# Moving the product of two convolution weight matrices into the first stage of a graph network kernel

**Profiler page.** The page is one execution under the profiler, slowest core; times in us unless marked ns, Lnnn a source line. Parts: engine busy times, 40 slices in busy tenths (PEclk is TensorE's granted clock), DMA queues, the critical chain, the costliest instruction groups (busy, mean ns, idle before and its releaser), DMA issues. The chain is left out here.

```text
span 6346.1 us, 70139 instructions
## 1 busy us (share of the span) xinstructions
PE 4242.2 (67%) x16383; PEld 3296.1 (52%) x16384; DVE 3314.0 (52%) x6625; ACT 642.9 (10%) x1568; POOL 4331.8 (68%) x4488
## 2 busy tenths in 40 slices
PE   0255555555655676556666666666789999999926
PEld 0134444334444455444444444445578888888825
DVE  4666555666665566566666666667721222222236
ACT  2000000000000010000000000000432222222214
POOL 6577777777777725777777777775047777777753
PEclk9977777888778788787787778778679999999968
DMA  3333333333333333333333333334442222222249
GB/s 113 118 109 102 103 103 105 103 104 104 103 108 108 105 90 106 105 105 105 105 105 105 105 105 105 105 105 120 137 124 60 59 75 67 59 67 72 62 171 356
DMA packets 361486, 677.25 MB, mean 107 GB/s; under 512 B 93644, under 2 KB 230611, under 8 KB 359872
## 3 DMA queue, kind: packets, MB, share of 16 engines
q0 software_dynamic: 193216, 430.42, 23.9%
q1 hardware_dynamic: 152298, 214.48, 10.0%
q10 hardware_dynamic: 15798, 30.41, 1.3%
HBM read 543.84 MB, written 132.75 MB: 107 GB/s over the span
## 5 line engine op out<-in xcount | busy, mean ns | idle before, releaser
L951 POOL DMA_INDIRECT v_got<-rows,gnn_idx x1568 | 1481.9, 945 | 631.5 <-issue 477.2
L951 POOL DMA_INDIRECT u_got<-rows,gnn_idx x1568 | 1517.2, 968 | 477.5 <-issue 477.5
L1366 PE MATMUL ps<-u_got,u_hot 128*128 x3328 | 1150.5, 507 | 834.9 <-issue 363.4
L1084 PE MATMUL ps<-v_got,v_hot 128*128 x3328 | 1138.8, 504 | 715.0 <-SPq L963 391.3
L1366 PEld LDWEIGHTS ps<-u_got,u_hot 128*128 128x128 f32 x3328 | 803.0, 252 | 1177.1 <-issue 1035.9
L1876 POOL DMA_INDIRECT a_got<-rows,ffn_idx x1122 | 1080.7, 963 | 342.0 <-issue 342.0
L1084 PEld LDWEIGHTS ps<-v_got,v_hot 128*128 128x128 f32 x3328 | 795.4, 250 | 986.8 <-issue 849.2
L1176 DVE TENSOR_TENSOR Z<-Z,ps 128x256 f32 x1664 | 698.6, 420 | 819.0 <-PE ps L1366 635.3
L1054 DVE TENSOR_TENSOR Z<-Z,ps 128x256 f32 x1664 | 698.9, 420 | 742.9 <-PE ps L1084 559.5
L1979 PE MATMUL ps<-a_xt,a_w 128*128 128x256 f32 x3136 | 703.6, 380 | 8.1 <-DMA a_b2r<-in_L_ffn_b 8.1
L1990 PE MATMUL ps<-a_w,a_hid 128*128 128x256 f32 x3136 | 700.8, 379 | 0.0
(11 more groups left out here) (402 smaller groups left out, 2860.0 us busy)
## 6 DMA issues: line engine op xcount, KB each, us to landing
made<-a_y SPq DMA_DIRECT2D x49, 1024.0 KB, 4.6
g_y<-made SPq DMA_DIRECT2D x49, 1024.0 KB, 14.0
u_got<-rows,gnn_idx POOLq DMA_INDIRECT x1568, 2.7
v_got<-rows,gnn_idx POOLq DMA_INDIRECT x1568, 2.7
a_got<-rows,ffn_idx POOLq DMA_INDIRECT x1122
places<-a_rows ACTq DMA_DIRECT2D x11, 1224.0 KB, 5.7
rows<-Z SPq DMA_DIRECT2D x7, 1792.0 KB, 12.2
rows<-Z SPq DMA_DIRECT2D x49, 256.0 KB, 2.2
```

Source lines behind the costliest of these rows:

```text
L951: nc.gpsimd.indirect_dma_start(out=got[:, g % SLOTS * QT + j, :], out_offset=None, in_=table, in_offset=bass.IndirectOffsetOnAxis(ap=idx[: ...
L1084: m = nc.tensor.matmul(part[:, s % 2, j, :], hot[:, s % 4, j, :], got[:, bass.ds(slots[j], 1), :], start=True, stop=True)
L1366: m = nc.tensor.matmul(part[:, k % 2, j, :], hot[:, k % 4, j, :], got[:, bass.ds(slots[j], 1), :], start=True, stop=True)
```

**Starting point.**

| what | value |
|---|---|
| device time, median of three | 6349.3 us |
| device time of the profiled execution | 6347.97 us |
| span of the profiled execution | 6346.1 us |
| PE (TensorE matmul) busy | 4242.2 us, 67% |
| DVE (VectorE) busy | 3314.0 us, 52% |
| ACT (ScalarE) busy | 642.9 us, 10% |
| POOL (GpSimd) busy | 4331.8 us, 68% |
| mean granted TensorE clock | 0.836 of full |

**Computes.**

```python
def gcn_conv(x, W, b, src, dst, num_nodes):
    loop = arange(num_nodes); src = concat([src, loop]); dst = concat([dst, loop])
    deg = segment_sum(ones_like(dst), dst); dinv = rsqrt(deg)
    norm = dinv[src] * dinv[dst]
    xw = x @ W
    return segment_sum(xw[src] * norm[:, None], dst) + b

h = gcn_conv(layernorm(x), W1, b1, src, dst, N)     # W1 is 256 x 512
h = gcn_conv(h, W2, b2, src, dst, N)                # W2 is 512 x 256
x = x + batch_norm(h, gamma, beta)
x = x + attention_gated_experts(layernorm(x))       # 4 experts, 4 heads; not touched by the change
```

**Patch.** The loads of W1, W2 and b1 go into `find_degrees`, on ScalarE's DMA queue behind the copies of the edge lists, into two arrays that are not in use yet there. TensorE transposes all eight blocks of W1 into two banks, ScalarE copies them out in one instruction, TensorE forms the product and the bias row, ScalarE copies those out, and one DMA stores the result (128 x 3 x 256) in `weights`, an array in device memory. All of this stands ahead of ScalarE's squaring of rows and of TensorE's last two matmuls of the stage. `between` loads `weights` with one DMA; its PE waits for the load behind the first transposes of Z, and its DVE behind the first two scalings.

```diff
 def find_degrees(...):
+        w1 = room[0][:, 0:KC * F].rearrange("p (k f) -> p k f", f=F)
+        w2 = room[1][:, 0:FC * D].bitcast(F32).rearrange("p (k d) -> p k d", d=D)
+        w1t, b12, folded = ...   # in the space of hot_lo, hot_w and fall
+        w1_turned = ps[:, 4:6, :].rearrange("p b (n q) -> p (b n) q", q=P)
+        product = ps[:, 6, :].rearrange("p (k d) -> p k d", d=D)
+        bias = ps[:, 7, :].rearrange("p (n d) -> p n d", d=D)
 scalar:
+                act.dma_start(w1[:, :, :], W1.rearrange("(k p) f -> p k f", p=P)).then_inc(s_w, 16)
+                act.dma_start(w2[:, :, :], W2.rearrange("(k p) f -> p k f", p=P)).then_inc(s_w, 16)
+                    act.dma_start(b1c[:, :], b1.rearrange("(k p) -> p k", p=P)).then_inc(s_w, 16)
+                act.wait_ge(s_wt, 1)
+                nc.scalar.copy(w1t[:, :, :], w1_turned).then_inc(s_w1t, 1)
+                act.wait_ge(s_wp, 1)
+                nc.scalar.copy(b12[0:1, :], bias[0:1, 0, :]).then_inc(s_b12, 1)
+                nc.scalar.copy(folded[:, 0:KC, :], product).then_inc(s_folded, 1)
+                act.wait_ge(s_bias, 1)
+                nc.scalar.copy(folded[:, KC, :], bias[:, 1, :]).then_inc(s_folded, 1)
+                act.wait_ge(s_folded, 2)
+                act.dma_start(weights, folded[:, :, :]).then_inc(s_kept, 16)
                 square_rows(nc, act, Z, junk, rstd, s_sub, s_each, s_sq)
                 act.wait_ge(s_rows, 64)
+                act.wait_ge(s_kept, 16)
 tensor:
+                pe.wait_ge(s_w, 48)
+                for f in range(FC):
+                    for k in range(KC):
+                        m = nc.tensor.transpose(w1_turned[:, f * KC + k, :], w1[:, k, f * P:(f + 1) * P], c["ident"][:, :])
+                m.then_inc(s_wt, 1)
+                for f in range(FC):
+                    nc.tensor.matmul(bias[0:1, 0, :], b1c[:, f:f + 1], w2[:, f, :], start=(f == 0), stop=(f == FC - 1))
+                pe.wait_ge(s_w1t, 1)
+                for k in range(KC):
+                    for f in range(FC):
+                        m = nc.tensor.matmul(product[:, k, :], w1t[:, f * KC + k, :], w2[:, f, :], ...)
+                m.then_inc(s_wp, 1)
+                pe.wait_ge(s_b12, 1)
+                nc.tensor.matmul(bias[:, 1, :], c["ones"][0:1, :], b12[0:1, :], start=True, stop=True).then_inc(s_bias, 1)
                 pe.wait_ge(s_first, 1)
 def between(...):
 sync:
-                sp.dma_start(w1[:, :, :], ...); sp.dma_start(w2[:, :, :], ...); sp.dma_start(b1c[:, :], ...)
+                sp.dma_start(folded[:, :, :], weights).then_inc(s_w, 16)
 tensor:
-                ... # 8 transposes, 8 + 4 + 1 matmuls, each copy waited for
                 turn(0, 0, True)
+                pe.wait_ge(s_w, 16)
                 pairs(pe, steps, product)
 vector:
-                ... # 8 copies of w1t, 2 of w12, 1 of b12, 1 of bias
                 scale(0, 0, True)
                 scale(1, 1, True)
-                dve.wait_ge(s_w12, KC + 2)
+                dve.wait_ge(s_w, 16)
                 pairs_but_last(dve, steps, finish)
```

More of the change, by code:

```diff
@@ L568, with find_degrees @@
 PIV_F = PIVOTS // PIV_P
-def find_degrees(nc, c, ps, x, Z, rstd, src, dst, src_rows, dst_rows, deg, windows_fall):
+def find_degrees(nc, c, ps, x, Z, rstd, src, dst, src_rows, dst_rows, deg, windows_fall, W1, b1, W2, weights, room):
     cols = columns_of(E_GNN)
@@ L611, in find_degrees @@
         junk = sb("junk", [P, 2, D])
+        w1 = room[0][:, 0:KC * F].rearrange("p (k f) -> p k f", f=F)
+        w2 = room[1][:, 0:FC * D].bitcast(F32).rearrange("p (k d) -> p k d", d=D)
+        w1t = hot_lo[:, 0:2 * D * F // P // P, :].rearrange("p n q -> p (n q)").bitcast(F32).rearrange("p (n q) -> p n q", q=P)
+        b1c = sb("b1c", [P, FC])
+        b12 = hot_w[:, :, :].rearrange("p n w -> p (n w)")[0:1, 0:2 * D].bitcast(F32)
+        folded = fall[:, 0:2 * (KC + 1) * D].bitcast(F32).rearrange("p (k d) -> p k d", d=D)
+        w1_turned = ps[:, 4:6, :].rearrange("p b (n q) -> p (b n) q", q=P)
+        product = ps[:, 6, :].rearrange("p (k d) -> p k d", d=D)
+        bias = ps[:, 7, :].rearrange("p (n d) -> p n d", d=D)
+        s_w, s_wt, s_w1t, s_wp, s_b12, s_bias, s_folded, s_kept = (
+            sem(n) for n in ("w", "wt", "w1t", "wp", "b12", "bias", "folded", "kept"))
         counted, small, moved = ps[:, 0, 0:NW], ps[:, 1, 0:2 * NW], ps[:, 2, 0:NW]
@@ L641, in _ @@
                     act.dma_start(to[E_GNN:flat].rearrange("(a n) -> a n", a=1), extra[:, n, 0:flat - E_GNN]).then_inc(s_rows, 16)
+                act.dma_start(w1[:, :, :], W1.rearrange("(k p) f -> p k f", p=P)).then_inc(s_w, 16)
+                act.dma_start(w2[:, :, :], W2.rearrange("(k p) f -> p k f", p=P)).then_inc(s_w, 16)
+                with nc.allow_non_contiguous_dma(reason="one bias vector onto partitions"):
+                    act.dma_start(b1c[:, :], b1.rearrange("(k p) -> p k", p=P)).then_inc(s_w, 16)
[8 more added lines that the diff above has]
+                act.dma_start(weights, folded[:, :, :]).then_inc(s_kept, 16)
                 square_rows(nc, act, Z, junk, rstd, s_sub, s_each, s_sq)
                 act.wait_ge(s_rows, 64)
+                act.wait_ge(s_kept, 16)
             @block.gpsimd
@@ L729, in _ @@
                 nc.tensor.matmul(flags, c["ones_b"][:, :], fall_b[:, :], start=True, stop=True).then_inc(s_falls, 1)
+                pe.wait_ge(s_w, 48)
[8 more added lines that the diff above has]
+                    for f in range(FC):
+                        m = nc.tensor.matmul(product[:, k, :], w1t[:, f * KC + k, :], w2[:, f, :], start=(f == 0), stop=(f == FC - 1))
+                m.then_inc(s_wp, 1)
+                pe.wait_ge(s_b12, 1)
+                nc.tensor.matmul(bias[:, 1, :], c["ones"][0:1, :], b12[0:1, :], start=True, stop=True).then_inc(s_bias, 1)
                 pe.wait_ge(s_first, 1)
@@ L1413, in _, with between @@
                 act.dma_start(key, merged[0:SC * P].bitcast(I32).rearrange("(p n) -> p n", n=SC)).then_inc(s_key, 16)
-def between(nc, c, ps, W1, b1, W2, Z, dinv, table):
+def between(nc, c, ps, weights, Z, dinv, table):
     T = 2
@@ L1427, in sem @@
             return c["sems"].enter_context(nc.alloc_semaphore("m_" + name))
[L1428 to L1434, removed]
+        folded = sb("folded", [P, KC + 1, D])
+        w12, bias = folded[:, 0:KC, :], folded[:, KC, :]
         zs = sb("zs", [P, 2, T, D])
@@ L1438, in between @@
         hp = ps[:, 2:4, :].rearrange("p s (t d) -> p s t d", d=D)
-        wp, bp = ps[:, 4, :], ps[:, 5, :]
-        s_w, s_b, s_wt, s_wc, s_wp, s_w12, s_zs, s_tp, s_zt, s_hp, s_add, s_h = (
-            sem(n) for n in ("w", "b", "wt", "wc", "wp", "w12", "zs", "tp", "zt", "hp", "add", "h"))
+        s_w, s_zs, s_tp, s_zt, s_hp, s_add, s_h = (sem(n) for n in ("w", "zs", "tp", "zt", "hp", "add", "h"))
         s_st = [sem("st0"), sem("st1")]
@@ L1460, in _ @@
             def _(pe):
[L1461 to L1483, removed]
                 def turn(k, s, first):
@@ L1520, in _ @@
             def _(dve):
[L1521 to L1532, removed]
                 def scale(k, s, first):
@@ L2397, in gnn_ffn @@
     dst_rows = dram("dst_rows", [columns_of(E_GNN), P], I32)
+    weights = dram("weights", [P, KC + 1, D])
     merged = dram("merged", [MERGED])
@@ L2429, in gnn_ffn @@
                 falls = gsb("windows_fall", [1, 1], I32)
-                find_degrees(nc, c, ps, x, Z, rstd, src, dst, src_rows, dst_rows, deg, falls)
+                find_degrees(nc, c, ps, x, Z, rstd, src, dst, src_rows, dst_rows, deg, falls, gW1, gb1, gW2, weights, (gnn_lo, gnn_idx))
                 c["sems"].give_back()
@@ L2442, in gnn_ffn @@
                 c["sems"].give_back()
-                between(nc, c, ps, gW1, gb1, gW2, Z, dinv, rows2)
+                between(nc, c, ps, weights, Z, dinv, rows2)
                 c["sems"].give_back()
```

**Estimate beforehand.** The prediction took a serial 24.3 us chain to hold up the stage between the convolutions, and PE and DVE to bound its 49 steps. Terms -20 + 1.75 + 0.5 gave about -18 us, or 6331 us, range 6323 to 6340.

**After the run.** New time over old: 0.9973, so close to no change.

The changed kernel takes 6333.3 us (median of ten executions, 6327.8 to 6337.9), against 6349.0 us of the kernel before in the same number. The ratio is 0.9973, with a 95% interval of 0.9965 to 0.9981, that is 12 to 22 us less. The profiled execution took 6337.4 us, near the upper end, and has a span of 6335.5 us.

The account below looks back on a forecast made before the run.

Parts of the forecast that it names:

- the load: Stage between the convolutions: one load replaces the chain, first product some 4.3 us after issue instead of 24.3, 20 us less.
- the clock gives some back: First products with Z in `between`: they become the slow records at TensorE's lower clock, charged 1.5 to 2 us.
- the first stage has room: First stage: engines with room take the same folding work, adding 0 to 1 us for traffic and semaphores.
- The feared way to a slower kernel: First stage: gathers delayed 5 us in each of seven groups, 35 us more, 6366 us; chance of slower 0.03.
- the 49 steps behind it ... don't change: Loop of `between`, behind the first product: steps bound by PE and DVE, forecast to stay unchanged.
- The sum: Whole kernel: -20 + 1.75 + 0.5, about -18 us, or 6331 us.

**Why the prediction was right, but for the loop.**

**The cause.** The folding of the weights was a chain on which the whole stage between the convolutions waited: 24.3 us from the issue of its loads to the first product with Z, in which every step waited for the one before. With the change that is 3.9 us, the landing of one load of the finished product. This is 20.4 us in the profiles, and the kernel became 15.7 us faster (6349.0 to 6333.3). With the folding deleted altogether it took 6331.5 us, and the 1.8 us between the two lie within their scatter, so doing it in the first stage is all but free. With the folding left in its old stage, but in the new form of eight transposes to one copy, it took 6342.0 us, and its first product came 16.2 us after the issue: 8.1 of the 20.4 us are the form, 12.3 the place.

**Right: the load.** Some 4.3 us to the first product were forecast, for 20 us less; it was 3.9, for 20.4.

**Right in size, with a step overlooked: the clock gives some back.** The forecast was that the slow matmul records, which the folding used to take on itself, would now be the first products with Z, for 1.5 to 2 us. They are: the first eight records took 3.62 us at a granted clock of 0.50 (1.2 GHz). With the folding in its old stage in the new form, the loop began at 1.00 (2.4 GHz), and they took 1.99 us. The way from the first product to the second row scaling is 7.2 us against 4.9, so a loop that begins at the lower clock pays 2.3 us. But the kernel before paid part of that too. Its folding did bring the clock to 1.00, and then the clock fell again at about 2307.2 us, ahead of the first product at 2309.0, after the short idle times of the folding's last steps. In these rows of the kernel before, by stretches in us, the granted clock is the third number from the end:

```profile
2302.00:2305.00 3.00, 2.91 (x14) 1.20 (x12) 0.48 (x2) 0.00 (x0) 0.00 (x0) 1.00 0.00 0
2305.00:2309.00 4.00, 2.47 (x10) 1.86 (x10) 2.53 (x5) 0.58 (x1) 0.00 (x0) 0.77 0.00 0
2309.00:2311.00 2.00, 2.00 (x7) 1.66 (x7) 0.14 (x1) 0.58 (x1) 0.00 (x0) 0.60 0.01 4
2311.00:2314.00 3.00, 3.00 (x17) 2.37 (x16) 2.01 (x4) 0.58 (x1) 0.00 (x0) 1.00 0.00 0
```

Its first eight product records took 2.76 us, and its second row scaling came 5.7 us after the first product. So the change costs 7.2 - 5.7 = 1.5 us in these first steps, which by the clock's rows are the clock's, at the lower edge of the forecast. Five extra matmuls ahead of the products, while TensorE only waited for the load, went with 2.52 us for the first eight records and a loop of 117.8 instead of 119.6 us. In that profile the clock had fallen before any of the five ran, 1.5 us ahead of the issue of the load and not 1.9 us behind it, so how much is theirs stays open. The Trainium skill ("TensorE: Matmul & The Clock Gate", the part on the clock gate) says that the throttled clock is the default and that activity releases it. The traces agree so far: in each of the eight profiles the granted clock went to 0.50 around TensorE's idle time at the head of this stage, and it was 1.00 again over the steady part of the loop.

**Right: the first stage has room.** 0 to 1 us was forecast for the same work there. TensorE's longest wait went from 145.8 to 138.1 us and ScalarE's idle time from 126.8 to 89.5, and neither set the end. The loads make the first group of gathers about 2 us late (62.3 to 63.0 us against 60.4 to 60.6). By the last group the kernels with the loads (185.1 to 186.8) nearly overlap those without (182.8 to 185.7), and at the stage between the convolutions no difference is left. The feared way to a slower kernel, 5 us of delay in each of seven groups, did not come about: the wait for gathers grew by 1.2 us in all.

**Wrong: "the 49 steps behind it ... don't change".** They take 1.9 us longer. The steps alternate between two buffers, and after a few of them the changed kernel's settle into 2.66 and 2.17 us in turn. Three row scalings in the kernel after, from the timeline:

```profile
2351.62 0.69 DVE L1540 TENSOR_TENSOR Z<-Z,dinv  x1
...
2353.78 0.69 DVE L1540 TENSOR_TENSOR Z<-Z,dinv  x1
...
2356.45 0.69 DVE L1540 TENSOR_TENSOR Z<-Z,dinv  x1
```

and in the kernel before:

```profile
2366.83 0.69 DVE L1547 TENSOR_TENSOR Z<-Z,dinv  x1
...
2369.20 0.69 DVE L1547 TENSOR_TENSOR Z<-Z,dinv  x1
...
2371.57 0.69 DVE L1547 TENSOR_TENSOR Z<-Z,dinv  x1
```

A pair takes 4.83 us in the one and 4.74 in the other, and TensorE shows it: of 90 us of the loop it is busy 88.92 in the kernel before (first fence) and 85.02 in the kernel after (second).

```profile
2325.20:2415.20 90.00, 88.92 (x459) 69.65 (x457) 75.70 (x115) 22.24 (x38) 0.00 (x0) 1.00 0.33 111
```

```profile
2310.90:2400.90 90.00, 85.02 (x450) 69.76 (x448) 74.41 (x113) 21.77 (x38) 0.00 (x0) 1.00 0.32 108
```

Why the kernel before stays out of the slower rhythm is open. Seven kernels with a changed stage have 4.83, among them one whose loop began at the full clock, one whose second transposes came early and one with the tiles at their old addresses, so none of the three is the cause by itself. The kernel before was profiled once only, and whether it always has 4.74 was not tried. Over the 44 steps from the second to the 46th this is 106.2 - 104.3 = 1.9 us.

**The sum.** The way from the first product to the second row scaling grew from 5.7 to 7.2 us, that is the 1.5 us put down to the clock. 20.4 - 1.5 - 1.9 for the rhythm leaves 17 us for the stage. The forecast was 18 us, and 15.7 was measured, with 12 to 22 us as the interval. The last 1 to 2 us between stage and measurement are not resolved: the aggregation stages vary by more than that from one execution to the next (from the last row scaling to the end, 3920.9 to 3924.6 us in the eight profiles).

**What to carry to other kernels.**

Work that depends on constants alone is worth moving when it stands at the head of a stage in which nothing else can run; what it brings is the time from the stage's start to its first real step, before and after, and not the busy time of the moved instructions. If it can't be moved, mend its form first: one copy for eight transposes, and the other engine's first steps put ahead of its wait, brought the first product 8.1 us nearer at the old place, and the kernel from 6348.5 to 6342.0 us. And ask what the removed work did on the side, at the very point where the next work begins: here it had brought up TensorE's clock, which had partly gone again by the first product, so that its removal cost 1.5 us.

**What the runs showed of the hardware.**

- TensorE's clock was still at 1.00 from 2285 to 2289 us in the changed kernel, though the engine had been idle since 2284.0, and it fell to 0.50 just after work had begun again at 2288.3. In a kernel whose first stage only loaded the weights and folded nothing, with the same work just ahead of it, the first transposes were already at 0.50 and took 1.11 us instead of 0.66. Against the issue of the load the fall came 1.9 us behind it in the one and 0.7 us behind it in the other, and the loop took 119.6 and 118.9 us. The Trainium skill ("TensorE: Matmul & The Clock Gate", the part on the clock gate) says that one kernel shows different numbers of slow matmuls from run to run; these two kernels, whose stage is the same, agree.
- A two-buffer loop over three engines, with fixed instructions, can run in more than one rhythm. With the folding in its old stage in the new form, the intervals between the first row scalings are those of the kernel before, to 0.01 us (2.17, 2.56, 2.16 against 2.16, 2.57, 2.16), and then they drift to 2.66 and 2.17 within 13 steps, where the kernel before is only at 2.54 and 2.20 after 45.
